# The first two replicated tiles of the first pair made by TensorE instead of by a store and loads

### What does this kernel compute?

```python
e = stack([tbl_f[ids[:, f]] for f in range(32)], axis=1)      # (1024, 32, 16), float32
x0 = xk = e
for W in (W0, W1, W2):                                        # (32, h_k, 64)
    xk = relu(einsum('bmd,bhd,mhk->bkd', x0, xk, W))
    outs.append(sum(xk, axis=2))
z = concatenate(outs, axis=1)                                 # (1024, 192)
h = maximum(concatenate([z, dense_ctx], axis=1) @ W_top1 + b_top1, 0)
h = maximum(h @ W_top2 + b_top2, 0)
y = h @ W_top3
```

### What does the change do?

For the first pair, tiles t = 0 and 1 of xrep are no longer loaded from DRAM. For each half, TensorE makes them with 0/1 matrices (`fields_sb`, a new constant of 128 KB) from the gathered block, into the lower halves of PSUM banks 4 to 7, and VectorE copies them to xrep. The matmuls stand between the weighing of the third and of the fourth group of squares (`make_tiles`), in two steps with a wait after each. The next pairwise sums and the spread of the second half wait for the copies, as they write the same banks. The loads of the six tiles left are issued without the former hold on tiles 6 and 7, which waited for GpSimd to issue the first pair's gathers, and the loads' semaphores are counted anew.

```diff
--- before.py
+++ after.py
@@ -37,7 +37,7 @@
 OLAST = PAIRS // 2 - 1
 
 
-def cin_tower(nc, ids, table, pick, spread, back, w0_ab, w0_diag, w1, w2, dense, wt1, bt1, wt2, bt2, wt3, out):
+def cin_tower(nc, ids, table, pick, spread, fields, back, w0_ab, w0_diag, w1, w2, dense, wt1, bt1, wt2, bt2, wt3, out):
 
 
 
@@ -53,13 +53,13 @@
 
         ids_sb = sb("ids_sb", [P, 1 + BATCH // QUADS], I32)
         rows_sb = sb("rows_sb", [P, BATCH // QUADS], I32)
-        issued = sb("issued", [1, 1])
         emb = [sb(f"emb{b}", [P, GCOLS]) for b in range(SLOTS)]
         xrep = [sb(f"xrep{b}", [P, TS, COLS]) for b in range(2)]
         x_dram = nc.dram_tensor("x_scratch", (SLOTS, FIELDS, COLS), F32, kind="Internal").ap()
 
         pick_sb = sb("pick_sb", [P, SUMS * P])
         spread_sb = sb("spread_sb", [P, P])
+        fields_sb = sb("fields_sb", [P, 2, P])
         back_sb = sb("back_sb", [P, SUMS * P])
         w0_in_sb = sb("w0_in_sb", [P, 2, SUMS * UNITS])
         w0_sb = sb("w0_sb", [P, SUMS, UNITS])
@@ -106,6 +106,8 @@
             at = 2 * CCOLS * c
             return banks[:, 4:4 + 2 * SS, at:at + 2 * CCOLS].rearrange("p (s g) x -> p s g x", g=2)
 
+
+        first_tiles = banks[:, 4:4 + QUADS, 0:2 * CCOLS].rearrange("p (t g) x -> p t g x", t=2)
         first_rows2 = banks[:, 1:1 + SS, :].rearrange("p s (g x) -> p s g x", g=2)
 
         own_acc = mlp[:, 0:UNITS]
@@ -119,7 +121,9 @@
         ids_in = sem("ids_in")
         rows_first = sem("rows_first")
         rows_ready = sem("rows_ready")
-        first_issued = sem("first_issued")
+        fields_in = sem("fields_in")
+        tiles_made = sem("tiles_made")
+        tiles_kept = sem("tiles_kept")
         gathered = [[sem(f"gathered{b}_{c}") for c in range(2)] for b in range(SLOTS)]
         x_stored = [[sem(f"x_stored{b}_{c}") for c in range(2)] for b in range(SLOTS)]
         xrep_in = [[sem(f"xrep_in{b}_{t}") for t in range(TS)] for b in range(2)]
@@ -233,8 +237,6 @@
             for p in range(PAIRS):
                 slot, quarter = p % SLOTS, p // SLOTS
                 if p == 1:
-
-                    nc.gpsimd.memset(issued[:], 0.0).then_inc(first_issued, 1)
                     pool.wait_ge(rows_ready, 1)
                 if p >= SLOTS:
 
@@ -242,6 +244,9 @@
                         pool.wait_ge(x_stored[slot][c], stored(slot, quarter - 1))
                     pool.wait_ge(own_squared, p - SLOTS + 1)
                     pool.wait_ge(sums_ready, SQ * (p - SLOTS + 1))
+                    if p == SLOTS:
+
+                        pool.wait_ge(tiles_made, 4)
                 for j in range(JS):
                     nc.gpsimd.indirect_dma_start(
                         emb[slot][:, j * DIM:j * DIM + DIM], None, table,
@@ -328,12 +333,9 @@
             sp.dma_start(w0_diag_sb[:], w0_diag).then_inc(w0_in, 16)
             sp.dma_start(back_sb[:], back).then_inc(w0_in, 16)
             store_half(0, 0)
-            load_half(0, 0, range(TS - 2))
-
-            sp.wait_ge(first_issued, 1)
-            load_half(0, 0, range(TS - 2, TS))
+            load_half(0, 0, range(2, TS))
             store_half(0, 1)
-            load_half(0, 1)
+            load_half(0, 1, range(2, TS))
             store_half(1, 0)
             store_half(1, 1)
             half_rows2(0, 1)
@@ -512,6 +514,7 @@
 
             act.dma_start(pick_sb[:], pick).then_inc(pick_in, 16)
             act.dma_start(spread_sb[:], spread).then_inc(spread_in, 16)
+            act.dma_start(fields_sb[:], fields.rearrange("p (t k) -> p t k", t=2)).then_inc(fields_in, 16)
             act.dma_start(w1_sb[:].rearrange("p t s k -> p (t s k)"), w1).then_inc(w12_in, 16)
             act.dma_start(w2_sb[:].rearrange("p t s k -> p (t s k)"), w2).then_inc(w12_in, 16)
             act.dma_start(wt1_sb[:, 0, :], wt1[0:P]).then_inc(mlp_in, 16)
@@ -615,15 +618,29 @@
                 nc.vector.tensor_tensor(prod[u][:].rearrange("p t (s g x) -> p t s g x", s=2, g=2), tiles, rows_u,
                                         ALU.mult).then_inc(prod_ready, 1)
 
+            def wait_tile(par, t, half):
+
+                dve.wait_ge(xrep_in[par][t], 16 * half if par == 0 and t < 2 else 16 * (half + 1))
+
+            def keep_tiles(c):
+
+                dve.wait_ge(tiles_made, 2 * c + 2)
+                nc.vector.tensor_copy(xrep[0][:, 0:2, HALF * c:HALF * c + HALF].rearrange(
+                    "p t (g x) -> p t g x", g=2), first_tiles).then_inc(tiles_kept, 1)
+
             def half_layer1(p, c):
+                if p == 0:
+                    keep_tiles(c)
                 dve.wait_ge(spread_done, p + 2 if p else c + 1)
                 for u in range(TS // 2):
-                    if p < 2 or c == 0:
+                    if p == u == 0:
+                        dve.wait_ge(tiles_kept, c + 1)
+                    elif p < 2 or c == 0:
                         for t in (2 * u, 2 * u + 1):
                             if p < 2 and c == 0:
-                                dve.wait_ge(xrep_first[t], 16 * (p + 1))
+                                dve.wait_ge(xrep_first[t], 16 * p if t < 2 else 16 * (p + 1))
                             else:
-                                dve.wait_ge(xrep_in[p % 2][t], 16 * (p // 2 + 1))
+                                wait_tile(p % 2, t, p // 2)
                     half_products(first1(p) + TS // 2 * c, u, c, xrep[p % 2], rows(p, c))
                     if p == 0 and c == 1 and u == 1:
                         reduce_first()
@@ -655,7 +672,7 @@
                 p, _, _, par, half = pair(i, n)
                 dve.wait_ge(yrep1_in[par], REPLICATED * filled(par, half))
                 for t in range(TS):
-                    dve.wait_ge(xrep_in[par][t], 16 * (half + 1))
+                    wait_tile(par, t, half)
                     products(first1(p) + t, t, xrep[par], yrep1[par])
                     if t in between:
                         reduce_together(between[t])
@@ -791,6 +808,8 @@
                 pe.wait_ge(gathered[0][c], GATHERED)
                 if c:
                     pe.wait_ge(squared, SUMS)
+
+                    pe.wait_ge(tiles_kept, 1)
                 for k in range(SUMS):
                     for q in range(QUADS):
                         mm = pair_sum(0, k, q, CCOLS * k, slice(CCOLS * c, CCOLS * c + CCOLS))
@@ -805,12 +824,29 @@
                 for k in range(SUMS):
                     pe.wait_ge(squared, SUMS * c + k + 1)
                     mm = weigh(k, c)
+                    if k == SUMS - 2:
+                        make_tiles(c)
                 mm.then_inc(layer0_done if c else layer0_half, 1)
 
             def spread_rows(s, g, to, cols, n=0):
 
                 at = UNITS * g + 32 * s
                 return nc.tensor.matmul(to, spread_sb[at:at + 32, :], y[n][at:at + 32, cols], start=True, stop=True)
+
+            def make_tiles(c):
+
+                pe.wait_ge(squared, SUMS * (c + 1))
+                for step in range(2):
+                    for t in range(2):
+                        for g in range(2):
+                            q = 2 * g + (step + t) % 2
+                            mm = nc.tensor.matmul(
+                                first_tiles[:, t, g, CCOLS * (q % 2):CCOLS * (q % 2) + CCOLS],
+                                fields_sb[FIELDS * q:FIELDS * q + FIELDS, t, :],
+                                emb[0][FIELDS * q:FIELDS * q + FIELDS, CCOLS * c:CCOLS * c + CCOLS],
+                                start=True, stop=True)
+                    mm.then_inc(tiles_made, 1)
+                    pe.wait_ge(tiles_made, 2 * c + step + 1)
 
             def spread_first():
 
@@ -983,6 +1019,7 @@
             pe.wait_ge(w0_step, 7)
             pe.wait_ge(mlp_free, 1)
             pe.wait_ge(spread_in, 16)
+            pe.wait_ge(fields_in, 16)
             first_sums(0)
             first_layer0(0)
             spread_first()
@@ -992,6 +1029,8 @@
             first_sums(1)
             half_layer1(0, 0, 1)
             first_layer0(1)
+
+            pe.wait_ge(tiles_kept, 2)
             spread(0, (1,))
             half_layer1(0, 0, 2)
             half_layer1(0, 0, 3)
@@ -1096,6 +1135,8 @@
     w0_ab = np.stack([w0[first, second], w0[second, first]]).reshape(2, 4, P, UNITS).transpose(2, 0, 1, 3)
     spread = (np.arange(P)[None, :] // 4 == np.arange(32)[:, None]).astype(np.float32)
 
+    fields = (np.arange(P)[None, None, :] % 4 + 4 * np.arange(2)[None, :, None] == m[:, None, None]).astype(np.float32)
+
     def product_weights(w):
         return w.reshape(TS, 4, SS, 32, UNITS).transpose(3, 1, 0, 2, 4).reshape(P, TS * SS * UNITS)
 
@@ -1104,6 +1145,7 @@
         "table": np.concatenate(tables, axis=0),
         "pick": np.tile(pick.reshape(FIELDS, SUMS * P), (QUADS, 1)),
         "spread": np.tile(spread, (QUADS, 1)),
+        "fields": np.tile(fields.reshape(FIELDS, 2 * P), (QUADS, 1)),
         "back": np.tile(pick.transpose(2, 1, 0), (1, 1, QUADS)).reshape(P, SUMS * P),
```

### What does the profiler show before the change?

How to read it: one execution, slowest core, us unless ns; L and a number is a source line. 1 busy time by engine, 2 the same in 40 slices (tenths; PEclk the granted TensorE clock), 3 DMA queues, 4 the chain that set the end, 5 groups by cost and what they waited for, 6 DMA issues and landing times.

```text
span 626.2 us, 10793 instructions
## 1 busy us (share of the span) xinstructions
PE 610.4 (97%) x3793; PEld 262.5 (42%) x3796; DVE 587.1 (94%) x286; ACT 203.2 (32%) x1089; POOL 433.7 (69%) x262
## 2 busy tenths in 40 slices
PE   6899999999999999999999999999999999999998
PEld 2555656553333333433433333333333333343433
DVE  1589999999999999999999999999999999999994
ACT  1303020312142524234252423425242342515551
POOL 5778788888888888888888888888888870000000
DMA  6547457758748193754819267290936639092300
GB/s 198 163 135 198 137 133 245 201 120 275 219 126 294 23 312 97 209 211 105 313 17 328 86 181 245 84 326 11 313 113 188 232 78 338 9 304 100 72 14 0
DMA packets 60575, 105.76 MB, mean 169 GB/s; under 512 B 16241, under 2 KB 27873, under 8 KB 60530
## 3 DMA queue, kind: packets, MB, share of 16 engines
q1 hardware_dynamic: 34914, 73.21, 34.5%
q10 hardware_dynamic: 17424, 29.87, 16.4%
q0 software_dynamic: 8192, 2.11, 3.3%
HBM read 72.42 MB, written 2.10 MB: 119 GB/s over the span
## 4 chain that ended last, share of the span: by engine, by line
PE 90%; DVE 3%; DMA 2%; issue 2%; POOL 1%; ACT 1%; SPq 0%; DVEq 0%
PE banks L876 58%; PE banks L849 9%; PE banks L764 9%; PE banks L745 5%; DVE prod L615 3%; PE banks L895 2%; PE banks L887 2%; PE banks L775 2%; POOL emb L246 1%; PE banks L813 1%; DMA xrep<-x_scratch 1%; PE banks L902 1%; ACT squares L407 0%; DMA ids_sb<-in_ids 0%; DMA x_scratch<-emb 0%
## 5 line engine op out<-in xcount | busy, mean ns | idle before, releaser
L246 POOL DMA_INDIRECT emb<-in_table,rows_sb x256 | 433.2, 1692 | 77.9 <-issue 77.7
L603 DVE TENSOR_TENSOR prod<-xrep,yrep 128x2048 f32<-128x2048 f32 x207 | 457.3, 2281 | 4.7 <-PE banks L876 2.4
L876 PE MATMUL banks<-prod,w_sb 128*64 128x512 f32 x1664 | 377.4, 595 | 1.5 <-ACT y_all L475 0.8
L876 PEld LDWEIGHTS banks<-prod,w_sb 128*64 128x64 f32 x1664 | 114.8, 137 | 220.5 <-issue 204.1
L491 ACT ACTIVATE pieces_out<-y_all 128x16 f32<-128x16 f32 x448 | 89.2, 207 | 27.4 <-DVE prod L603 18.5
L849 PE MATMUL banks<-prod,w_sb 128*64 128x256 f32 x768 | 86.9, 381 | 3.0 <-DVE prod L615 2.1
L407 ACT ACTIVATE squares<-banks 128x1024 f32<-128x1024 f32 x60 | 58.2, 1024 | 93.8 <-PE banks L745 93.8
L491 ACT ACTIVATION_READ_ACCUMULATOR pieces_out<-y_all (+1 forms) x448 | 86.1, 193 | 0.0
L615 DVE TENSOR_TENSOR prod<-xrep,banks 128x2048 f32<-128x2048 f32 x28 | 61.9, 2277 | 11.0 <-DMA xrep<-x_scratch 11.0
L849 PEld LDWEIGHTS banks<-prod,w_sb 128*64 128x64 f32 x768 | 53.8, 137 | 35.3 <-issue 7.6
L764 PE MATMUL banks<-squares,w_sb 128*64 128x512 f32 (+1 forms) x272 | 63.6, 569 | 0.2 <-ACT squares L417 0.2
(11 more groups left out here) (54 smaller groups left out, 128.3 us busy)
## 6 DMA issues: line engine op xcount, KB each, us to landing
xrep<-x_scratch SPq DMA_DIRECT2D x112, 512.0 KB, 6.9
yrep<-y_all ACTq DMA_DIRECT2D x102, 256.0 KB
xrep<-x_scratch SPq DMA_DIRECT2D x32, 256.0 KB, 4.3
emb<-in_table,rows_sb POOLq DMA_INDIRECT x256, 4.3
yrep<-y_all SPq DMA_DIRECT2D x14, 128.0 KB, 2.9
x_scratch<-emb SPq DMA_DIRECT2D x52, 32.0 KB
w_sb<-in_w ACTq DMA_DIRECT2D x2, 512.0 KB, 6.9
yrep<-y_all ACTq DMA_DIRECT2D x6, 128.0 KB, 3.8
```

The source lines that it names most:

```text
L246: nc.gpsimd.indirect_dma_start(emb[slot][:, j * DIM:j * DIM + DIM], None, table, bass.IndirectOffsetOnAxis(ap=rows_sb[:, JS * p + j:JS * p ...
L603: nc.vector.tensor_tensor(prod[t % RING][:], xr[:, t:t + 1, :].to_broadcast([P, SS, COLS]), yr[:], ALU.mult).then_inc(prod_ready, 1)
L876: mm = nc.tensor.matmul(to[UNITS * c:UNITS * c + UNITS, :], w[:, t, s, :], prod[t % RING][:, s, HALF * c:HALF * c + HALF], start=(t == 0 a ...
```

### What were the times without the change?

| | |
|---|---|
| time, median of 3 runs | 629.45 us (629.07 to 630.38) |
| the profiled execution's own time | 628.26 us |
| span of its trace | 626.2 us |
| TensorE matmul busy | 610.4 us, 97% |
| VectorE busy | 587.1 us, 94% |
| GpSimd busy | 433.7 us, 69% |
| ScalarE busy | 203.2 us, 32% |
| chain that ended last | PE 90%, DVE 3%, DMA 2%, issue 2% |
| granted TensorE clock, mean | 1.0 |

### What was expected?

The prediction took TensorE as the chain from the second half's spread on: 0.2 us from the first half plus 1.45 us from the second gave 1.65 us, 629.45 + 1.65 = 631.1 us, range 629.8 to 632.4.

### Faster or slower?

Run time went up by 0.54%.

| | before | after |
|---|---|---|
| median of 22 runs | 629.18 us | 631.57 us |
| lowest and highest of them | 627.97 and 631.10 us | 629.46 and 641.99 us |
| profiled execution's own time | 628.26 us | 629.80 us |
| span of its trace | 626.2 us | 628.0 us |
| TensorE matmul busy | 610.4 us | 612.4 us |

The changed kernel is slower: ratio 1.0054, 95% interval 1.0032 to 1.0075. The ratio leaves out runs over 1.5% above a kernel's fastest, here the two at 641.08 and 641.99 us. The medians lie 2.39 us apart. The changed kernel's runs do not lie in one bunch as those of before do: 15 of 22 took 629.46 to 633.16 us, median 630.77 us, and 7 took 636.1 us or more. So two things have to be explained: a constant part, 630.77 - 629.18 = 1.59 us, which the trace holds, and a scatter.

What follows compares the result with a forecast made beforehand.

Steps and rivals of the forecast that it cites:

- The DMA waits go, but the rows made by TensorE set the first products: VectorE's first products: without DMA waits they still wait for spread rows; about 0.2 us lost first half, second 0.8 us late.
- The cost of making the tiles, 1.45 us a half: TensorE ahead of the last weighing matmuls: 0.6 us of matmuls plus two waits of 0.42 us on its own result.
- the copy hidden: Second half: the copy, near 32.8 to 34.0 us, hides behind the last weighing and its activation.
- a forecast of 1.4: First half: part of make_tiles fits beside the squaring, so about 1.4 us is added and the spread ends near 22.9 us.
- The delay is carried to the end: VectorE's wait at 60.10 us: TensorE's delay of 1.45 plus 0.2 us reaches VectorE whole, and no DMA wait absorbs it.
- the chain without a gap: From VectorE's second-half start near 34.9 us, TensorE alone bounds the kernel until VectorE waits 1.15 us for it at 60.10 us.
- That this constant part is all: Whole kernel: the measured time grows by the critical path's sum, 1.65 us, to 631.1 us; slower given 0.60.

### Why the prediction had the constant part right and missed the scatter

**The DMA waits go, but the rows made by TensorE set the first products (right).** The first products need two things, tiles of xrep and the rows that TensorE replicates in its spread. The prediction said that taking DMA out of VectorE's two waits gains nothing, as the products need rows that TensorE makes behind the new tiles. In the trace after, the first products start at 23.11 us for 22.65 us and the second half's at 35.36 us for 34.09 us, both released by the spread:

```profile
23.11 8.88 DVE L618 TENSOR_TENSOR prod<-xrep,banks 128x2048 f32<-128x2048 f32 x4 [1.45 <-PE banks L834]
```

The row names only what came last; taking that away leaves the next: behind DMA, 1.2 us earlier in the first half (spread done at 21.44 us) and 0.7 us earlier in the second (33.37 us), stood the spread, and the change lengthened the way to it by more than that.

**The cost of making the tiles, 1.45 us a half (right in its sum, in part by luck).** The prediction added 0.6 us for the matmuls and twice 0.42 us for TensorE's waits on its own result, 1.45 us, and held the copy hidden. From the first weighing to the spread the second half took 32.66 - 30.28 = 2.38 us before and 34.58 - 30.75 = 3.83 us after, 1.45 us more. From the first pairwise sums to the spread the first half took 4.54 us before (15.43 to 19.97) and 5.82 us after (15.78 to 21.60), 1.28 us more, for a forecast of 1.4. The parts differ: the tiles' matmuls took 1.09 us with the wait between their steps, each of the two waits shows as 0.28 us of idling in the rows of the weight loads, and in the second half the ReLU began 32.22 - 30.28 = 1.94 us behind the weighing's start before and 34.02 - 30.75 = 3.27 us after, so the making cost 1.33 us. The copy had been thought hidden in the second half and wasn't: it ended the spread's wait,

```profile
34.58 0.71 PE L834 MATMUL banks<-y_all,spread_sb 32*128 32x256 f32 x8 [0.61 <-DVE xrep L628]
```

where the ReLU had done so before with 0.48 us, and so it added about 0.1 us. That these two misses cancel is luck. That the copy runs at 1.22 us for 1,024 elements of a partition, as the estimate from a reduction had it (1.20 us), is in line with the Trainium skill, "VectorE: DVE Perf Modes", section "Why PSUM operands drop a tier", by which an fp32 operand in PSUM leaves VectorE at its plain rate; the trace agrees.

**The delay is carried to the end (right, to about a microsecond).** The prediction took TensorE's delay as 1.65 us, 0.2 us from the first half and 1.45 us from the second, passed to VectorE at its wait near 60 us and kept from there. That product moved from 60.10 to 62.03 us, 1.93 us: 0.46 us from the first half's products and 1.45 us from the second half. Of the 0.46 us, 0.35 us isn't the change's path at all: the first gather let the pairwise sums start at 15.78 us for 15.43 us in that execution. TensorE was not the chain without a gap, as the prediction had it: in both kernels ScalarE's squares stand on it near 50 us, and VectorE's products behind 70 us; they moved along. In a second trace of the changed kernel, of 630.58 us, that product moved by 1.45 us only (61.55 us), but the span grew by 2.6 us (628.8 us), so another microsecond was lost behind it. Executions of the kernel before differ by that much too (628.0 to 631.1 us). The span grew by 1.8 us in the first trace, and the 15 runs of the changed kernel below 634 us have a median 1.59 us above the kernel before.

**That this constant part is all (the step that failed).** The sum for the critical path was taken for the change of the measured time, 1.65 us or 0.26%, with a range that reached 632.4 us. Measured was a ratio of 1.0054, 0.0054 x 629.18 = 3.4 us, with 1.0032 to 1.0075. The constant part fills only half of it. The other half comes from long executions: 7 of 22 took 636.1 to 642.0 us, 5 to 11 us above the median of the others, and the ratio counts five of them. None of the kernel before's came above 631.1 us. Nothing in the sum stood for a cost that strikes some executions only.

**What the scatter is not.** TensorE idled 2.17 us ahead of the first pairwise sums in the changed kernel, for 0.47 us before, and all seven long runs show a mean granted clock below 1.0. But it isn't this gap: with it filled by 8 more warm-up matmuls 4 of 12 runs were long (635.5 to 639.4 us), and the kernel before with a gap of 2.98 us had a lowered clock in every run and took 628.5 to 630.9 us. Nor can a lowered clock be the whole of it wherever it fell: a run with a mean clock of 0.995 and a span of 640.2 us lost at most 0.005 x 640.2 = 3.2 us by it (an estimate), and this one took 641.99 us, 11.2 us above the median of the short ones. For the seven long runs that bound is 1.9 to 7.0 us, and each of them took about 3 us or more beyond it. The scatter isn't the load of the new constant: with that alone the kernel before took 627.8 to 629.8 us. It isn't the missing hold on the first half's loads of tiles 6 and 7: with the hold back the changed kernel still had 4 of 6 runs at 636.1 to 639.6 us, and the kernel before without it had none above 632.6 us.

**What it may hang on (not shown).** Two kernels point to where TensorE's instructions lie, a third doesn't. The changed program is 67 instructions longer ahead of TensorE's main loop. The kernel before, with its warm-up rewritten so that the loop stands 67 instructions later and no tile made, had 2 of 12 runs long (635.7 and 636.3 us), where 131 runs of the kernel before and of three other variants of it had none above 634 us. The changed kernel, with its loop 189 instructions further and so back at its former place within blocks of 256, took 630.4 to 631.9 us in 6 runs with none long, which a rate of 3 in 10 to 18 in 51 long runs, as in the other changed kernels, would give by chance in 12 to 7% of cases. But with its loop 41 instructions further, at a third place, 3 of 10 runs were long (635.1 to 637.5 us), the same mixture as in the changed kernel. The instruction packets of TensorE's queue in the page before and in the page after:

```profile
q8 instruction: 23, 0.38, 0.3%
```

```profile
q8 instruction: 24, 0.39, 0.3%
```

They are of 16 KB each, 256 instructions of 64 bytes, and TensorE's compiled program grew from 6,102 to 6,169 instructions, over 24 x 256 = 6,144. The Trainium skill, "Advanced Engine Details and Errata", section "ISA Cache", gives 16 KB, 256 instructions, as the unit in which instructions are held, and 128 KB as TensorE's store. The packets agree with the unit, and a loop of 1,719 instructions, 107 KB, agrees with the store: no trace here shows such a packet between 300 and 455 us, in the loop's second pass.

Whether and how the placement costs time is open. The guess that the block behind the loop pushes out its first block and has to be fetched again was put to the test by moving the loop's end 17 instructions past a block's edge: only 3 of 10 runs were long, and no TensorE instruction packet lay in the second pass. But no trace caught a long execution, so where its 5 to 11 us stand wasn't seen; by the bound above about 3 us or more of each are something else than the lowered clock, which may follow a standstill of TensorE. All three rewritten warm-ups also changed the form of the warm-up itself, and the counts are small. One rival was left untested, late loads of replicated rows in the main loop: with the gap filled, the trace of a run of 631.3 us has VectorE waiting 2.24 us for such a load until 199.17 us, and TensorE idle for 0.8 us behind it; the longest such wait was 0.5 us in the changed kernel's trace and 1.2 us in that of the kernel before, and TensorE didn't idle behind either.

**The main cause, stated outright.** The change put about 1.45 us of TensorE work and waits ahead of the spread of the second half, where TensorE is the chain from then on (the contraction at 39.01 us moved to 40.94 us), and took away DMA waits with less than that behind them: a constant 1.6 us. The first half adds 0.46 us in the trace, 0.35 us of it a later gather. The other half of the measured 3.4 us is the scatter. It came in 21 of 61 runs of the changed kernel and of three variants of it (the gap filled, the hold put back, the loop 41 instructions later), and in none of 6 of the one that had its loop moved back; its cause stays open.

### What carries over to other kernels?

Before replacing a transfer, look for the operand that arrives next: the gain is at most the gap to it, here 1.2 and 0.7 us, and work put on the engine that makes this next operand comes off it. Where that engine is the chain, as TensorE from the second half on, the work is paid in full, 1.45 us here. A wait of TensorE for its own matmuls stands in the sum beside the matmuls, 0.28 to 0.47 us each here. When a change adds code to the engine that bounds the kernel, time it in more runs than a trace and three timings, and trace a long execution before naming its cause.

### What did the runs show of the hardware that had not been expected?

A lowered clock early in the kernel was nearly free. With the warm-up ahead of the first pairwise sums taken out of the kernel before, TensorE idled 2.98 us there and had 0.57 of full speed from 16 to 20 us; this moved the first product by 0.3 us, as DMA had been the later arrival, and the median by 1.1 us with a ratio of 1.0008 (0.9995 to 1.0021). With only the new constant loaded and 2.24 us of idling ahead the clock fell too, to 0.61 in these 4 us (the columns: us from:to, us; busy time of PE, PEld, DVE, ACT and POOL with their instructions; granted clock, DMA's share, GB/s),

```profile
16.00:20.00 4.00, 3.93 (x42) 2.32 (x39) 0.00 (x0) 2.06 (x4) 3.09 (x4) 0.61 0.29 53
```

and its first product began at 22.72 us, 0.07 us later than before. The changed kernel's profiled execution idled 2.17 us at the same place and kept 1.00. The Trainium skill, "TensorE: Matmul & The Clock Gate", section "What's actually happening", has the lowered clock as the state of rest that activity lifts; the falls behind 2.98 and 2.24 us of idling agree.

Rewriting only the warm-up of the kernel before, 12,160 columns for 12,288, moved the median by 0.9 us and gave 2 of 12 runs of 636 us. In its trace the first product started 1.7 us later, at 24.35 for 22.65 us, as its tiles from DRAM landed later. Whether the place of the code, the form of the warm-up or chance made the long runs is not shown.
